# Edge slots from one product of 52 columns a chunk, with the halves added on VectorE

### What is the reference?

```python
h = jnp.maximum(_layernorm(x, axis=-1), 0.0)
x = x + _L0_gnn_ref(h, adj, L0_gnn_W, L0_gnn_a)
...
# in a layer
e = jax.nn.leaky_relu(e, negative_slope=0.2)
e = jnp.where((adj == 0)[:, :, None], -jnp.inf, e)
alpha = jax.nn.softmax(e, axis=1)
out = jnp.einsum('ijh,jhd->ihd', alpha, Wh).reshape(n, heads * d)
```

### What was edited?

The two bf16 matrices stand side by side in one tensor of 52 columns, and one product a chunk gives both parts, unsummed, in PSUM. ScalarE copies the lower parts of a group to SBUF (new `act_lower`, between the signs of the next groups), and VectorE adds them to the upper parts into a new SBUF tensor, from which its later operations read.

```diff
@@ -479,7 +479,7 @@
         self.evac, self.x_new, self.ex_in, self.ex_out = sem("evac"), sem("x_new"), sem("ex_in"), sem("ex_out")
         self.missed_ok, self.met_sum, self.sym_ok, self.sym = sem("missed"), sem("met"), sem("sym_ok"), sem("sym")
         self.summed, self.warmed = sem("summed"), sem("warmed")
-        self.zed, self.own_in = sem("zed"), [sem(f"own{n}") for n in range(4)]
+        self.zed, self.low_ok, self.own_in = sem("zed"), sem("low_ok"), [sem(f"own{n}") for n in range(4)]
         self.out = sem("out")
         dr = lambda n, s, d=F32: nc.dram_tensor("s_" + n, s, d).ap()
         self.flag_d, self.sym_d = dr("flag", [1, 1], I32), dr("sym", [1, 1], I32)
@@ -537,7 +537,8 @@
             with ExitStack() as own:
                 s2 = lambda n, s, d=F32: sb(n, s, d, own)
                 s2("under", [P, 6 * KT * LAYERS[0].slot])
-                self.rh = [s2("rh0", [P, T, 26], BF16), s2("rh1", [P, T, 26], BF16)]
+                rh = s2("rh", [P, T, 52], BF16)
+                self.rh = [rh[:], rh[:, :, 0:26], rh[:, :, 26:52]]
                 self.kk, self.jv = s2("kk", [P, 4 * KT]), s2("jv", [P, 4 * KT])
                 self.eix, self.i24 = s2("eix", [P, KT]), s2("i24", [P, SLOTS])
                 u = s2("u", [P, 2 * EC + T * 26 + 4 * KT * SLOTS])
@@ -547,6 +548,7 @@
                 self.eq = u[:, 2 * EC + T * 26:2 * EC + T * 26 + 4 * KT * SLOTS].rearrange("p (c s) -> p c s", c=4 * KT)
                 self.segb, self.seg = u[0:T, 0:FW // 2].bitcast(BF16), u[0:T, EC:EC + FW]
                 self.irt = u[0:T, 2 * EC + T * 26 + 4 * KT * SLOTS - EC:]
+                self.lower, self.found4 = s2("lower", [P, 4, KT, 26]), s2("found4", [P, 4, KT, 26])
         with ExitStack() as own:
             s2 = lambda n, s, d=F32: sb(n, s, d, own)
             self.gb = s2("gb", [P, LOW + RING * KT * max(L.slot for L in LAYERS[0:3])])
@@ -892,6 +894,17 @@
             e.activation(self.sgn[:, t % 2, :], self.iotaE, ACT.Sign,
                          bias=self.small[:, 7, t:t + 1]).then_inc(self.signed)
 
+    def halves(self, g):
+
+        h = g % 2
+        return self.ps[:, 2048 * h:2048 * h + 2048].rearrange("p (j n) -> p j n", j=4)[:, :, 0:52 * KT].rearrange(
+            "p j (k h s) -> p j k h s", k=KT, h=2)
+
+    def act_lower(self, e, g):
+        e.wait_ge(self.rowed, g + 1)
+        e.wait_ge(self.taken, g)
+        e.activation(self.lower[:], self.halves(g)[:, :, :, 1], ACT.Copy).then_inc(self.low_ok)
+
     def act_root(self, e, l, m):
         st, t = self.stat, self.tiles(m)
         a, b = t[0] % 2, t[-1] % 2 + 1
@@ -1435,9 +1448,9 @@
         e.tensor_copy(rl[:, :, 24:25], sm[:, 5, :].unsqueeze(2)).then_inc(self.v)
         e.wait_ge(self.v, vs.up())
         e.wait_ge(self.iotas, 4)
-        e.tensor_copy(rh[0][:], rl).then_inc(self.v)
-        e.wait_ge(self.v, vs.up())
-        e.tensor_tensor(rh[1][:], rl, rh[0][:], ALU.subtract).then_inc(self.split)
+        e.tensor_copy(rh[1], rl).then_inc(self.v)
+        e.wait_ge(self.v, vs.up())
+        e.tensor_tensor(rh[2], rl, rh[1], ALU.subtract).then_inc(self.split)
         for t in range(4):
             self.vec_span(e, t)
 
@@ -1449,10 +1462,12 @@
             h = g % 2
             for t in range(4 * g + 4, min(4 * g + 8, T)):
                 self.vec_span(e, t)
-            B = self.ps[:, 2048 * h:2048 * h + 2048].rearrange("p (j n) -> p j n", j=4)[:, :, 0:26 * KT].rearrange(
-                "p j (k s) -> p j k s", k=KT)
+            B = self.found4[:]
             e.wait_ge(self.rowed, g + 1)
-            e.wait_ge(self.split, 1)
+            e.wait_ge(self.low_ok, g + 1)
+            e.wait_ge(self.v, vs.n)
+            e.tensor_tensor(B, self.halves(g)[:, :, :, 0], self.lower[:], ALU.add).then_inc(self.taken)
+            e.wait_ge(self.taken, g + 1)
             e.tensor_tensor(kk4, wide(self.eix[:], 1, 4), B[:, :, :, 24], ALU.subtract).then_inc(self.v)
             vs.up()
             e.tensor_copy(self.irel[:, 4 * g:4 * g + 4, :], B[:, :, :, 25]).then_inc(self.v)
@@ -1462,8 +1477,8 @@
             vs.up()
             e.tensor_tensor(self.eq, wide(self.i24[:], 1, 4 * KT), wide(self.kk[:], 2, SLOTS), ALU.is_equal).then_inc(self.v)
             e.wait_ge(self.v, vs.up())
-            e.tensor_tensor(eq4, eq4, B[:, :, :, 0:24], ALU.mult).then_inc(self.taken)
-            e.wait_ge(self.taken, g + 1)
+            e.tensor_tensor(eq4, eq4, B[:, :, :, 0:24], ALU.mult).then_inc(self.v)
+            e.wait_ge(self.v, vs.up())
             e.tensor_reduce(self.jv[:], self.eq, AX, ALU.add).then_inc(self.v)
             e.wait_ge(self.v, vs.up())
             e.tensor_scalar(self.idx[:, 4 * g:4 * g + 4, :].rearrange("p t k -> p (t k)"), self.jv[:], -1.0, 0.0,
@@ -1809,9 +1824,8 @@
                 t = 4 * g + j
                 e.wait_ge(self.spanned, t + 1)
                 for k in range(KT):
-                    for s in range(2):
-                        m = e.matmul(self.bank(4 * h + j, 26 * k, 26), self.ST[:, t, P * k:P * k + P], self.rh[s][:, t, :],
-                                     start=(s == 0), stop=(s == 1))
+                    m = e.matmul(self.bank(4 * h + j, 52 * k, 52), self.ST[:, t, P * k:P * k + P], self.rh[0][:, t, :],
+                                 start=True, stop=True)
             m.then_inc(self.rowed)
         e.wait_ge(self.listed, 8)
         for k in range(KT):
@@ -2072,7 +2086,9 @@
             s.act_look(e)
             s.act_signs(e, 0, 4)
             with e.If(chosen(e, s.flag, s.flag_d)):
-                s.act_signs(e, 4, T)
+                for g in range(8):
+                    s.act_signs(e, 4 * g + 4, min(4 * g + 8, T))
+                    s.act_lower(e, g)
                 for L in LAYERS[0:3]:
                     s.act_layer(e, L, 0, 17)
                 with e.If(chosen(e, s.sym, s.sym_d)):
```

### What does the profiler show before the change?

How to read it: one execution, slowest core, us unless ns; L and a number is a source line. 1 busy time by engine, 2 the same in 40 slices (tenths; PEclk the granted TensorE clock), 3 DMA queues, 4 the chain that set the end, 5 groups by cost and what they waited for, 6 DMA issues and landing times.

```text
span 2005.2 us, 25363 instructions
## 1 busy us (share of the span) xinstructions
PE 1334.2 (67%) x7265; PEld 970.9 (48%) x7265; DVE 1444.3 (72%) x4007; ACT 1211.2 (60%) x2974; POOL 1134.1 (57%) x1172
## 2 busy tenths in 40 slices
PE   3565421777777526777778267788886777777775
PEld 2434221555656325555555244555553655655564
DVE  2878897878787536776677356777773878788877
ACT  6767453688888515665665256777774355455544
POOL 0000047777776077777772677777744766566650
PEclk9995555787777667777777578988898888878888
DMA  9999134444454144555551445555535776667660
GB/s 353 388 389 354 50 63 124 122 130 135 129 136 112 32 116 129 133 131 130 131 134 54 115 132 150 148 151 156 157 98 162 231 214 198 186 194 214 194 187 28
DMA packets 163551, 320.35 MB, mean 160 GB/s; under 512 B 31562, under 2 KB 80464, under 8 KB 163408
## 3 DMA queue, kind: packets, MB, share of 16 engines
q0 software_dynamic: 64512, 191.91, 35.0%
q1 hardware_dynamic: 81200, 105.63, 15.7%
q10 hardware_dynamic: 17696, 21.12, 3.1%
HBM read 288.74 MB, written 29.84 MB: 159 GB/s over the span
## 4 chain that ended last, share of the span: by engine, by line
POOL 26%; PE 23%; DVE 15%; issue 12%; DMA 4%; ACT 2%; SPq 1%; DVEq 0%; ACTq 0%; POOLq 0%
POOL s_gb L810 26%; PE ps L1925 17%; PE ps L1889 4%; DMA s_early<-s_q 3%; DVE s_F L1554 2%; DVE s_F L1556 2%; PE ps L1851 2%; DVE s_gb L1609 1%; DVE s_sc L1541 1%; SPq L642 1%; DVE s_stat L1187 1%; DVE s_xs L1661 1%; DVE s_xs L1654 1%; DVE s_xs L1658 1%; DVE s_rc L1620 1%
## 5 line engine op out<-in xcount | busy, mean ns | idle before, releaser
L810 POOL DMA_INDIRECT s_gb<-s_tab,s_ji x1152 | 1129.5, 981 | 573.7 <-issue 345.1
L1925 PE MATMUL ps<-s_gb,s_S 128*128 128x264 f32 (+1 forms) x2304 | 608.9, 429 | 57.9 <-DVE s_gb L1609 52.9
L1925 PEld LDWEIGHTS ps<-s_gb,s_S 128*128 128x128 f32 x2304 | 490.9, 216 | 157.0 <-DVE s_gb L1609 58.2
L1008 ACT ACTIVATE s_S<-s_count,s_ji 128x128 f32<-128x128 f32 x1152 | 350.1, 391 | 167.0 <-PE ps L1925 144.2
L1609 DVE TENSOR_TENSOR s_gb<-s_gb,ps 128x768 f32<-128x768 f32 x384 | 341.8, 948 | 11.7 <-ACT ps L1024 11.3
L1851 PE MATMUL ps<-s_wx,s_hT 128*128 128x264 f32 (+2 forms) x512 | 254.0, 638 | 131.4 <-ACT s_hT L926 81.6
L1851 PEld LDWEIGHTS ps<-s_wx,s_hT 128*128 128x128 f32 x512 | 123.5, 267 | 194.7 <-ACT s_hT L926 94.4
L1015 ACT ACTIVATE s_S<-s_S,s_ones 128x384 f32<-128x384 f32 x384 | 207.1, 607 | 0.0
L1506 DVE TENSOR_TENSOR s_sc<-s_sx,s_gb 128x72 f32<-128x72 f32 (+3 forms) x51 | 10.9, 214 | 199.7 <-DMA s_gb<-s_tab,s_ji 199.7
L1537 DVE TENSOR_TENSOR s_tmp<-ps,s_gb 128x512 f32<-128x512 f32 (+1 forms) x160 | 98.0, 629 | 75.7 <-PE ps L1889 56.7
L1889 PE MATMUL ps<-s_early,s_rows_of 128*128 128x256 f32 x416 | 127.5, 461 | 35.8 <-DVE s_tmp L1537 26.7
(11 more groups left out here) (206 smaller groups left out, 1959.4 us busy)
## 6 DMA issues: line engine op xcount, KB each, us to landing
s_adj<-in_adj_dram SPq DMA_DIRECT2D x32, 2048.0 KB, 16.3
s_gb<-s_tab,s_ji POOLq DMA_INDIRECT x1152, 3.2
s_mine<-s_tab SPq DMA_DIRECT2D x128, 128.0 KB, 2.4
s_tab<-s_tb ACTq DMA_DIRECT2D x32, 256.0 KB, 2.6
s_tab<-s_tb ACTq DMA_DIRECT2D x31, 260.0 KB, 2.9
s_xs<-in_x_dram SPq DMA_DIRECT2D x8, 512.0 KB, 16.1
s_early<-s_q SPq DMA_DIRECT2D x32, 128.0 KB, 4.1
s_tab<-s_tb ACTq DMA_DIRECT2D x15, 257.0 KB, 2.9
```

Source lines behind the costliest of these rows:

```text
L810: e.indirect_dma_start(gb[:, 0, k, 0:L.row], None, self.tab_d[L.n], bass.IndirectOffsetOnAxis(ap=self.idx[:, t, k:k + 1], axis=0)).then_in ...
L1008: m = e.activation(self.s_part(U)[:, i, :], self.count[:], ACT.Square, bias=self.irel[:, t, k:k + 1], scale=-1.0)
L1925: m = e.matmul(o, S[:, i, :], g4[:, 0, k, lo:lo + D + 2 * L.heads], start=(k == 0), stop=(k == KT - 1))
```

### How long did it take before?

| | before |
|---|---|
| median of three runs | 2006.31 us (2004.93 to 2018.94) |
| profiled execution | 2007.01 us, span 2005.2 us |
| busy, share of the span | TensorE 67%, VectorE 72%, ScalarE 60%, GpSimd 57% |
| VectorE busy, 260 to 310 us | 9.86 us of each 10 |
| TensorE busy, 260 to 310 us | 2.6 to 3.2 us of each 10 |
| ScalarE busy, 260 to 310 us | 5.6 to 5.8 us of each 10 |
| granted TensorE clock, 200 to 330 us | 0.50 |
| GpSimd idle before gathers, 262 to 620 us | 81.1 us in 266 gaps of at most 0.3 us; 19.4 us once, for the first `idx` (L1469); 0.9 us in 3 waits for TensorE |

### What was expected?

The prediction took VectorE to bound the edge-slot stage, with its delay reaching the end in full: 2006.3 + 9.4 (added operations) - 0.4 (cheaper reads) = 2015.3, stated as 2015 us, range 2008 to 2023.

### What happened to the run time?

About level: a run takes 0.35% more time than it did.

| | before | after |
|---|---|---|
| median | 2008.98 us (42 runs, 1998.66 to 2018.94) | 2015.95 us (42 runs, 2008.50 to 2024.31) |
| ratio after / before | | 1.0035, 95% interval 1.0025 to 1.0046: +7.0 us (+5.0 to +9.2) |
| span of the profiled execution | 2005.2 us | 2013.4 us |
| mean granted TensorE clock | 0.780 | 0.779 |
| stage of the edges: VectorE writes the flag (start), segments sent (end) | 248.20 to 334.75: 86.55 us | 247.62 to 343.67: 96.05 us |

The median before was 2006.31 us in the three runs known at first; over 42 runs, made beside the changed kernel, it is 2008.98 us. Single runs of one kernel differ by up to 20 us, so the time is told by the ratio of many, and the span of one profile does not tell it.

What follows compares the result with a forecast made beforehand.

Steps and rivals of the forecast that it cites:

- VectorE bounds the stage, TensorE is off the path: Edge-slot stage, about 250 to 328 us: VectorE has no idle time worth naming, so halving TensorE's products saves nothing.
- The size of the added operation: Edge-slot stage: one wide VectorE add per group, 1141 ns plus 0.04 us wait, 9.4 us over eight groups.
- Cheaper reads from SBUF, 0.4 us in all: Edge-slot stage: VectorE's small reads, now from SBUF, give back perhaps 0.05 us a group, 0.4 us in all.
- ScalarE's copy is hidden: Edge-slot stage: copy under 1254 ns; a sign and a copy, under 2.5 us, fit beside two VectorE spans, 2.8 us.
- The delay reaches the end: From the segments' sending into layer 0: no slack, GpSimd gathers without a pause, so nothing later takes the loss back.
- the first sums shift alike: Start of layer 0: the first sums move later as GpSimd's gathers do; no separate size given.
- GpSimd stands about 8 us at tile 6: Layer 0's gathers: GpSimd starts 1.2 us later, then waits about 8 us at tile 6 for the segments.
- TensorE paces layer 0 and absorbs the shift: Layer 0, rival: a TensorE sum at a better clock sets the pace, end at 2005 us; no separate chance given.
- The sum: Whole kernel: 2006.3 + 9.4 - 0.4 = 2015.3 us, stated as 2015 us.

### Why was the prediction right?

The main cause of the measured +7.0 us (+5.0 to +9.2) is one VectorE operation of 128 x 936 elements that the change adds to each of eight groups, in a stage where VectorE has no idle time. The stage grew from 86.55 to 96.05 us. The longer stage puts off VectorE's own start of layer 0, its first scan, from 351.63 to 360.75 us. With that operation alone added to the kernel before, the stage took the same 96.05 us and the kernel 6.4 us more (+2.4 to +10.5); with ScalarE's copy alone it took 86.66 us and the kernel was unchanged (ratio 0.9988, 0.9967 to 1.0009).

- **VectorE bounds the stage, TensorE is off the path.** Right. The single product cut TensorE's busy time there from 20.9 to 18.2 us, and TensorE's wait for VectorE's spans grew by 10 us. With two products put back into the changed kernel the stage was 0.18 us longer. The total of columns is the same either way, and a tile's nine products of 52 columns took 0.57 us against 0.66 us for eighteen of 26, at a granted clock of 0.50, the lower level of 1.2 GHz.
- **The size of the added operation.** It was put at 1141 ns, scaled from 864 to 936 elements; it took 1126 ns. With its wait a group grew from 9.23 to 10.41 us, which is 1.18 us as forecast. The Trainium skill, "VectorE: DVE Perf Modes", in its section on the TRN2 errata, gives an fp32 `tensor_tensor` add as (N + 151) / 0.96 ns; for 936 elements that is an estimate of 1132 ns, and this trace agrees within 6 ns.
- **Cheaper reads from SBUF, 0.4 us in all.** Wrong. Three later operations of a group read SBUF in place of PSUM and none got faster by more than 1 ns: the first small subtraction went from 184 to 226 ns, the small copy from 189 to 188, the wide multiply from 1053 to 1058. The stage grew by 9.50 us, not by 9.0. A table in the same section of the Trainium skill has 58 fixed cycles from SBUF against 120 from PSUM for VectorE, which would make these reads cheaper; this trace does not show it, neither for the two operations with one of two sources moved nor for the copy, whose only source moved, and the measurement decides.
- **ScalarE's copy is hidden.** Right, and with more room than forecast: 933 ns each, against the 1254 ns that were taken as a ceiling. VectorE never waited for it.
- **The delay reaches the end.** Right, but not by the path that was named first. The prediction took GpSimd, which gathers rows ahead into a ring of eight tiles, for the engine without slack: its first gather of tile 6 waits for the segments' transfer and was read as beginning at 339.61 us, just behind it. That row is a gather of tile 5; tile 6 began at 342.12 us, about 2.2 us after it could have (an estimate: the 2.94 us between the issue of the next transfer and this gather, less the 0.73 us that the same step takes in the changed kernel, where GpSimd does wait). The change moved the first gather of tile 6 by 6.33 us, VectorE's first scan by 9.12 us and the first gather of layer 1 by 8.71 us, and the chain of work through layer 0 runs from that scan over TensorE's sums (half of it) and VectorE's next scans, with no gather in it. GpSimd was idle 57.5 us before its first gather of layer 1. With ScalarE's copy alone, the three moved by 0.66, 2.25 and 2.83 us; with the operation four times, by 33.76, 36.50 and 38.02 us. Layer 0 follows VectorE's start. The prediction had this too, in the words that the first sums shift alike.
- **GpSimd stands about 8 us at tile 6.** It stood 7.96 us, which is in part luck. The forecast had no slack at tile 6, and the 2.2 us that were there were made up by GpSimd getting from its first gather to that point in 70.3 us, where it had needed 72.4 us before.
- **TensorE paces layer 0 and absorbs the shift.** This was the way to the other side, with the end at the old time. Its first half is borne out, since TensorE's sums are on the chain; its second is not, since they start behind VectorE's scan: the first sum moved from 356.62 to 365.73 us. With the operation done four times in place of once the stage was 37.8 us longer than before and the kernel 41.6 us slower (+35.2 to +48.1). So at least 35.2 of 37.8 us reach the end, and a rival by which only three quarters pass (28 us) is out. Nor did a better clock go with a shorter time: of 27 runs of the kernel before, the 8 with a mean granted clock of 0.83 had a median of 2011.2 us and the 19 with 0.77 to 0.78 one of 2010.9 us.
- **The sum.** About 9 us were forecast and 7.0 us measured, with the 9.0 inside the interval and the 9.5 us of the stage just above its end. That the predicted 2015 us lies so near the median of 2015.95 us is in part luck: the base of three runs (2006.31 us) lay 2.7 us under that of all 42 (2008.98 us), and the forecast cost 2.0 us over the measured one.

What stays open: the 2.5 us between the longer stage and the measured +7.0. Layers 0 and 1 did not give them back in the profile (the first gather of layer 1 was 8.71 us later and that of layer 2, at 1120.39 against 1111.89 us, 8.50 us), and with two products, where the stage was as long, 10.9 us were measured (+6.2 to +15.5). The later layers wander by more than that from one execution to the next: between the profiles of these two kernels, equal from layer 0 on, the first gather of the last layer differs by 2.9 us (1537.48 and 1534.57) and the span by 4.1 us. A fixed slack of 2.5 us in the last layers is not excluded: with the operation four times it would leave 35.3 us, just inside the interval. Nor was it tried whether VectorE's start of layer 0 can be uncoupled from the stage; it stood 10.9 us (10.7 before) for a transfer of weights that SyncE issues behind the segments.

### What carries over to other kernels?

In a stage where one engine has no idle time, ask of a fusion on another engine what it makes the bound engine do: here an accumulation that TensorE had done in PSUM within its idle time became a VectorE operation of 1.13 us, eight times, and the fusion itself gave back at most 0.2 us. Before calling an engine behind the stage the one that carries the delay, count its instructions to the one that waits, and follow the chain of the next stage: the most visible wait, GpSimd's 7.96 us at its ring, was not on it, and the engine that had set the stage's length also started the next one.

### What was not expected of the hardware?

- ScalarE copied 128 x 936 fp32 elements from PSUM in 933 ns, while its Sign of 128 x 1152 elements from SBUF, with a bias column, takes 1250 ns. What of this is the function, the source or the bias was not separated.
- VectorE's subtraction of 128 x 36 elements took 226 ns with both sources in SBUF, one of them written by the operation just before, against 184 ns with one source in PSUM; with two products in the changed kernel it took 255 ns, with the add alone 236. No run shows why.
- At a granted clock of 0.50, eighteen products of 26 columns took 0.66 us and nine of 52 took 0.57 us, so halving the number of products, weight loads included, saved 14% for the same columns.
